# Another order of the instruction lists in a sandwich layer kernel, and attention outputs copied by ScalarE

## The chip, the cores and the metric

The kernel runs on one core of a Trainium2 chip. The metric is the device time of one launch in microseconds. Its engines are PE (TensorE), DVE (VectorE), ACT (ScalarE), POOL (GpSimd) and SP (SyncE); each works through its own list of instructions strictly in the order in which the program puts them down, and they wait for one another by semaphores.

## The reference

For each of 32 batch elements of 256 tokens by 128 channels, two residual blocks follow each other:

```
x = x + layernorm(attn(layernorm(x)))        # block A
x = x + layernorm(ffn(layernorm(x)))         # block B
attn: q = rms(x Wq); k = rms(silu(conv4(x Wk))); v = silu(conv4(x Wv))       16 heads of 64
      f = cumsum(log_sigmoid(x Wf + bf));  softmax(q k' / 8 + f_t - f_s, causal) v
      rms(out) * silu(x Wg) @ Wo
ffn:  h = rms(x); 16 heads of 8, causal softmax; x = x + (heads @ wo, first 32 channels zero)
      4 experts on rms(x): e0 gelu, e1 swiglu, e2 four layers, e3 three; best 2 of 4 by softmax gate
      x + weighted sum of experts (first 32 channels zero)
```

All in float32 at the borders. Inside, most products are made of two float16 parts of each operand ("hi" and "lo"), in three matmuls.

## The kernel before

**A software pipeline of batches.** Everything is unrolled over *segments* (here: periods). In one period five *blocks* of work run side by side, each for another batch: X (load, first layer norm, its transpose, gate logits, three of four value projections) is two batches ahead, A (the first attention) one, C (output projection of A, second layer norm, projection of the small attention) none, B (small attention, residual, routing, first expert layers of e1) one behind and E (the other experts, output) two behind (`BLOCKS_AHEAD`, L58). There are 36 periods; each block has work in 32 of them, and 28 have all five.

**Order by hand.** Each engine has one list, in the call `run(engine, stage, ...)`: POOL's at L724, ACT's at L927, DVE's at L1404, PE's at L1778. `run` (L391) puts all the stages of one period down in that order, then those of the next. There is no planner: the order of a list is the order on the engine, and a stage whose input is late stops all behind it.

**Banks.** PE writes to PSUM: two `work` banks, two score tiles of two banks and two `pv` banks. A ring (`Ring`, L83) hands the banks out in the order of the lists WORK, SPARE and SCORES (L45 to L55): PE may take a bank for a name when the engine that reads the name two places before has freed it. `take` (L1441) is that wait.

**The steps that the prediction speaks of.** *q00* to *q11*, *k00* to *k11*: projections by 128 tokens and 512 columns (L1466), a q of 3 matmuls, a k or v of 12 (four taps). ACT makes the tanh (L762), DVE the silu (L1094), which frees the bank. *v00* to *v10* are of block X, *v11* of block A; *g00* to *g11* the output gates. `cumulate` (L1505) sums the log gates along time, and waits for DVE's series: `gates` (L1040), ACT's exp (L781), `gates_log_first` (L1056, five operations), `gates_log_rest` (L1065, nine). POOL splits the sum in three (L603), SP moves it through DRAM to the rows of q2 and k2. `output_a` (L1592) is the output projection, behind it on DVE `stats_of_o`, `layernorm_o`, `stats_of_b`, `layernorm_b` (L1188 to L1225), each waiting for one inverse root of POOL (L597). `route_weights` (L1306) are 13 small operations of DVE. `turn_pads` (L1620) transposes the padded q and k of the small attention; `scores_b` and `values_b` are its pairs, ACT's exp is L803. k and q of A are transposed by units of two pairs (`k_unit`, `q_unit`, L1517), split in hi and lo by ACT (L787, L793) and DVE (L1147, L1151), and moved by DMA, k by SP, q by POOL (L692 to L700), into the stacked operands; the first attention step waits for these and for the decay rows. `attend_a(p)` does the scores of pair p (L1540 to L1542) and the values of pair p - 1 (L1557 to L1559), whose copy to `o_sb` is `copy_o` (L1156). POOL squares and gates the outputs (`square_o`, L642; `gate_o`, L654). `residual_b`, `normalize_b` (L1284: a sum, a wait for POOL, two scalings at L1289) lead to `turn_xf`; `turn_x` to `split_xT` (L1037). The gelu layers e2a, e3a, e0, e2b, e3b, e2c use the score tiles (ACT L891, L892; DVE L1342).

## Time and profile before

| What | us |
|---|---|
| median of 3 runs | 3249.41 |
| the three runs | 3216.35, 3249.41, 3250.9 |
| the profiled execution | 3211.25 |
| its span | 3209.5 |
| mean granted TensorE clock | 0.916 of full speed |
| busy: PE, PEld, DVE | 2694.1 (84%), 1832.8 (57%), 2408.0 (75%) |
| busy: ACT, POOL | 1487.2 (46%), 1198.0 (37%) |

Busy time of PE is that of pipelined matmuls: it overlaps the next one, so that a stretch of busy PE is not a stretch at its peak. The chain of work that ended last covers but 6% of the span here, so the page says little by it; the waits and windows of one period say more. PEclk is the share of full clock granted: 1.00 is 2.4 GHz, 0.50 is 1.2 GHz. "[0.67 <- DVE ...]" behind a row is the idle time before it and who ended it.

### The profile page before, as it was taken

How to read it: one execution, taken by the hardware profiler on the slowest of the kernel's cores; microseconds unless marked ns; L12 is line 12 of the kernel's file. 1: busy time of each engine (PE TensorE's matmuls, PEld its weight loads, DVE VectorE, ACT ScalarE, POOL GpSimd, SP SyncE). 2: the span in 40 equal slices, each digit the busy share in tenths (PEclk: the TensorE clock that was granted, in tenths of full speed). 3: DMA queues.
4: the chain of work that ended last, by engine and by line, in shares of the span. 5: the costliest groups of instructions: out<-in, count | busy, mean ns of one | idle time of the engine just before them, and what ended most of it. 6: DMA issues, size and time to landing. Idle time of an engine off the chain costs nothing. (4 is left out here: it accounts for less than half of the span.)

```text
span 3209.5 us, 60029 instructions
## 1 busy us (share of the span) xinstructions
PE 2694.1 (84%) x22080; PEld 1832.8 (57%) x22080; DVE 2408.0 (75%) x5922; ACT 1487.2 (46%) x2593; POOL 1198.0 (37%) x1761
## 2 busy tenths in 40 slices
PE   0788988888898888889888889888889898889875
PEld 0455555665665556656566656556666556656553
DVE  5577778787777877777777777787777777777754
ACT  0334554444555444455534455544445544455543
POOL 2344333334433343443333443334343333443321
PEclk9999999999999999899989899999889888899987
DMA  3111110111111011111011111101111101111100
GB/s 112 46 44 45 46 36 20 40 44 46 47 45 35 19 44 44 46 46 43 25 29 44 46 46 43 32 21 46 44 46 45 37 14 45 45 46 43 31 16 6
DMA packets 125114, 128.43 MB, mean 40 GB/s; under 512 B 30484, under 2 KB 111768, under 8 KB 124568
## 3 DMA queue, kind: packets, MB, share of 16 engines
q1 hardware_dynamic: 100248, 74.22, 8.4%
q0 software_dynamic: 24576, 50.38, 6.4%
q8 instruction: 178, 2.92, 0.4%
q14 instruction: 112, 0.92, 0.1%
HBM read 18.85 MB, written 4.98 MB: 7 GB/s over the span
## 5 line engine op out<-in xcount | busy, mean ns | idle before, releaser
L803 ACT ACTIVATE probs<-scores 128x768 f32<-128x768 f32 x512 | 402.3, 813 | 291.7 <-PE scores L1542 252.1
L626 POOL TENSOR_TENSOR o_sb<-arena 128x512 f32<-128x512 f32 x128 | 132.9, 1038 | 628.5 <-DVE arena L1094 628.5
L762 ACT ACTIVATE tanh_a<-work 128x512 f32<-128x512 f32 x256 | 152.9, 597 | 425.4 <-PE work L1466 422.3
L1466 PE MATMUL work<-w_k,xh 128*128 128x512 f16 x1024 | 305.2, 380 | 36.3 <-DVE arena L1094 36.3
L1094 DVE SCALAR_TENSOR_TENSOR arena<-tanh_a,work 128x512 f32<-128x512 f32 x256 | 173.0, 685 | 177.2 <-ACT tanh_a L762 177.2
L1540 PE MATMUL scores<-arena 128*128 128x256 f16 (+1 forms) x1024 | 264.9, 268 | 2.8 <-DMA arena<-o_sb 2.8
L1541 PE MATMUL scores<-q,k 70*128 70x256 f16 (+3 forms) x1024 | 254.9, 269 | 0.0
L692 POOL DMA_DIRECT2D q<-o_sb x128 | 69.5, 543 | 446.9 <-ACT o_sb L793 446.7
L1557 PE MATMUL pv<-vs,probs 128*128 128x65 f32 x1024 | 227.0, 309 | 3.0 <-ACT probs L803 2.8
L1558 PE MATMUL pv<-vs,probs 128*128 128x65 f32 x1024 | 227.7, 309 | 0.0
L1559 PE MATMUL pv<-vs,probs 128*128 128x65 f32 x1024 | 226.3, 307 | 0.0
L1542 PE MATMUL scores<-mask,identb 128*128 128x128 bf16 x1024 | 222.2, 237 | 0.0
L1517 PE MATMUL work<-ident,arena 128*128 128x128 f32 x1024 | 170.5, 294 | 51.2 <-DVE o_sb L1151 23.6
L1151 DVE SCALAR_TENSOR_TENSOR o_sb<-work,w_col,o_sb 128x256 f16<-128x256 f32 x256 | 112.1, 479 | 134.7 <-ACT o_sb L793 133.6
L1466 PE MATMUL work<-w_k,xl 128*128 128x512 f16 x512 | 194.0, 379 | 0.0
L1557 PEld LDWEIGHTS pv<-vs,probs 128*128 128x128 f32 x1024 | 186.9, 228 | 5.2 <-ACT probs L803 3.1
L1558 PEld LDWEIGHTS pv<-vs,probs 128*128 128x128 f32 x1024 | 185.5, 226 | 0.0
L1466 PEld LDWEIGHTS work<-w_k,xh 128*128 128x128 f16 x1024 | 93.6, 98 | 159.3 <-DVE arena L1094 61.0
L1559 PEld LDWEIGHTS pv<-vs,probs 128*128 128x128 f32 x1024 | 184.0, 224 | 0.0
L1466 PE MATMUL work<-w_v,xh 128*128 128x512 f16 x512 | 180.9, 440 | 0.0
L642 POOL TENSOR_TENSOR arena<-o_sb 128x512 f32<-128x512 f32 (+1 forms) x96 | 127.2, 1325 | 142.9 <-DVE o_sb L1161 142.9
L1147 DVE TENSOR_TENSOR arena<-work,arena 128x512 f16<-128x512 f32 x128 | 88.4, 691 | 119.1 <-ACT arena L787 119.1
(334 smaller groups left out, 7310.0 us busy)
## 6 DMA issues: line engine op xcount, KB each, us to landing
arena<-arena SPq DMA_DIRECT2D x512, 64.0 KB, 2.3
arena<-o_sb POOLq DMA_DIRECT2D x512, 64.0 KB, 2.2
k<-arena SPq DMA_DIRECT2D x256, 64.0 KB, 2.1
q<-o_sb POOLq DMA_DIRECT2D x256, 64.0 KB, 2.0
x_load<-in_L_attn_x SPq DMA_DIRECT2D x32, 128.0 KB, 2.1
x_keep<-in_L_attn_x SPq DMA_DIRECT2D x32, 128.0 KB, 2.1
out<-x_keep SPq DMA_DIRECT2D x32, 128.0 KB, 1.8
arena<-in_L_attn_kconv_w SPq DMA_DIRECT2D x1, 2048.0 KB
```

The source lines that it names most:

```text
L626: pool.tensor_tensor(ksq[:, t, lo:lo + HALF], ks[:, t, lo:lo + HALF], ks[:, t, lo:lo + HALF], ALU.mult).then_inc(k_squared.sem, 1)
L762: act.activation(tanh_a[:, n % 2, :], bank[:], ACT.Tanh, scale=0.5).then_inc(tanh_kg.sem, 1)
L803: act.activation(probs[kept][:], score_banks[slot][:, :, 0:3 * P], ACT.Exp).then_inc(scores_read[slot], 1)
L1094: dve.scalar_tensor_tensor(out=dst, in0=th, scalar=1.0, in1=src, op0=ALU.add, op1=ALU.mult)\
L1466: last = pe.matmul(out_ap, lhs(a, j), rhs(b, j), start=start and n == 0, stop=stop and n == total - 1)
L1517: last = pe.transpose(bank[:, i * T + t * P:i * T + (t + 1) * P], src[:, t, c * P:(c + 1) * P], ident[:])
L1540: pe.matmul(dst, k1[:, i, p, keys], q1[:, i, p, toks], start=True, stop=False)
L1541: pe.matmul(dst, k2[rows[i], i, p, keys], q2[rows[i], i, p, toks], start=False, stop=False)
L1542: last = pe.matmul(score_banks[slot][:, i, cols.start:cols.start + P], identb[:], mask[:], start=False, stop=True)
L1557: pe.matmul(bank[:, 0, i, :], pr[:, 0:P], keys[0], start=True, stop=True)
L1558: pe.matmul(bank[:, 1, i, :], pr[:, P:T], keys[0], start=True, stop=False)
L1559: last = pe.matmul(bank[:, 1, i, :], pr[:, T:T + P], keys[1], start=False, stop=True)
```

## The change

It reorders all four lists and two bank rings. The transposes of the pads and their copies by ACT go from block C at the end of a period to block B near the start of the next. `gates_log_first` and `gates_log_rest` go from block X at the end of a period to block A in the next, behind `layernorm_b`; `cumulate` goes from behind k00 to behind k10, and `take_cum` and POOL's `split_cum` follow. Pairs of the small attention and expert layers stand among the key projections, k11 and v11 are cut in two halves. `normalize_b` is cut in a sum (`sum_x2`) and a scaling, and moves up ahead of `finish`; POOL's `square_x2` goes ahead of `rstd_f`. The transposes of x and xf and the gate logits go behind the last attention pair. `copy_o` moves from DVE to ACT. The float32 buffer of e2c is another. The lists after ("..." for what is left out; the lists before stand above or in the removed lines):

```diff
...
-WORK = ([("A", "q00"), ("A", "k00"), ("A", "cum"), ("A", "k01"), ("A", "q01"), ("A", "k10"), ("A", "q10"), ("A", "k11"),
-         ("A", "q11"), ("C", "qk")]
+WORK = ([("A", "q00"), ("A", "k00"), ("B", "kpT"), ("B", "qpT"), ("A", "k01"), ("A", "q01"), ("A", "k10"), ("A", "cum"),
+         ("A", "q10"), ("A", "k11"), ("A", "q11"), ("C", "qk")]
...
-        + [("B", "oB0"), ("B", "oB1"), ("A", "kT3"), ("A", "qT3"), ("B", "aT"), ("E", "down0"), ("E", "down1"),
-           ("B", "wo0"), ("B", "wo1"),
-           ("A", "g00"), ("A", "g01"), ("A", "g10"), ("A", "g11"), ("X", "xT"), ("X", "gate_logits"),
-           ("B", "xfT"), ("B", "route"), ("B", "e1a"), ("B", "e1b"), ("X", "v00"), ("X", "v01"), ("C", "kpT"), ("C", "qpT")])
...
-SPARE = [("C", "attn_out"), ("B", "outB0"), ("C", "hT"), ("A", "v11"), ("B", "outB1"), ("C", "vv"), ("X", "v10")]
+        + [("B", "oB0"), ("B", "oB1"), ("A", "kT3"), ("A", "qT3"), ("B", "aT"), ("B", "wo0"), ("B", "wo1"),
+           ("E", "down0"), ("E", "down1"), ("A", "g00"), ("A", "g01"), ("A", "g10"), ("A", "g11"), ("X", "xT"), ("B", "xfT"),
+           ("X", "gate_logits"), ("B", "route"), ("B", "e1a"), ("B", "e1b"), ("X", "v00"), ("X", "v01")])
+
+SPARE = [("C", "attn_out"), ("B", "outB0"), ("C", "hT"), ("B", "outB1"), ("A", "v11"), ("C", "vv"), ("X", "v10")]
...
-                  "e2c": in_tanh[1]}
+                  "e2c": in_region[0]}
...
-            run(pool, square_k(0, 0), ("A", split_cum), ("C", rstd_o), ("C", rstd_b), square_k(0, 1), ("E", swiglu_lo),
-                square_k(1, 0), square_k(1, 1), ("C", square_b), ("C", weight_q),
+            run(pool, square_k(0, 0), ("C", rstd_o), ("C", rstd_b), square_k(0, 1), ("E", swiglu_lo), square_k(1, 0),
+                ("A", split_cum), square_k(1, 1), ("C", square_b), ("C", weight_q),
...
-                ("A", lambda s: stack_q(s, 3)), ("C", norm_b), ("E", rstd_f), ("X", rstd_a), ("B", square_x2),
+                ("A", lambda s: stack_q(s, 3)), ("C", norm_b), ("B", square_x2), ("E", rstd_f), ("X", rstd_a),
...
-                ("A", lambda s: gate_o(s, 1)), ("B", route), ("A", lambda s: square_o(s, 2)), ("A", lambda s: gate_o(s, 2)))
+                ("A", lambda s: gate_o(s, 1)), ("A", lambda s: square_o(s, 2)), ("A", lambda s: gate_o(s, 2)), ("B", route))
...
-                    if 4 <= n < 6 and "E" in seg.offset:
-                        act.wait_ge(hid_lo.sem, seg.of(hid_lo, LO_PARTS.index(("e0", "e2c")[n - 4]) + 1))
+                    if n == 4 and "E" in seg.offset:
+                        act.wait_ge(hid_lo.sem, seg.at("E", hid_lo, LO_PARTS.index("e0") + 1))
...
+            def copy_o(seg, p):
+                act.wait_ge(*multiplied(seg, f"A{p}"))
+                src = out_banks[p % 2][:, 0:4 * (DH + 1)].rearrange("p (t h d) -> p t (h d)", t=TT, h=2)
+                dst = o_sb[:, :, 2 * p:2 * p + 2, :].rearrange("p t h d -> p t (h d)")
+                act.activation(dst, src, ACT.Copy).then_inc(o_copied.sem, 1)
...
+            run(act, project_q("q00"), tanh_kg_of("k00"), ("B", copy_k_pads), ("B", copy_q_pads), tanh_kg_of("k01"),
+                attend_b(0, 1), project_q("q01"), tanh_kg_of("k10"), attend_b(2, 3), ("C", copy_hT), project_q("q10"),
+                attend_b(4, 5), ("B", lambda s: copy_outT_b(s, 0)), attend_b(6, 7), ("E", fetch_gelu), gelu_of("e2a", h2a),
+                gelu_of("e3a", h3a), tanh_kg_of("k11"), project_q("q11"), gelu_of("e0", h0), gelu_of("e2b", h2b),
+                ("B", lambda s: copy_outT_b(s, 1)), ("C", copy_qk), gelu_of("e3b", h3b), turn("kT", k_turned, 0),
+                turn("qT", q_turned, 0), gelu_of("e2c", h2c), ("A", lambda s: tanh_of_v(s, 3)), ("E", fetch_exp),
+                turn("kT", k_turned, 1), turn("qT", q_turned, 1), ("C", copy_v), attend_a(0), turn("kT", k_turned, 2),
+                turn("qT", q_turned, 2), attend_a(1), copy(0), turn("kT", k_turned, 3), turn("qT", q_turned, 3), attend_a(2), copy(1),
+                ("B", copy_aT), attend_a(3), copy(2), attend_a(4), copy(3), attend_a(5), copy(4), tanh_kg_of("g00"), tanh_kg_of("g01"), attend_a(6), copy(5), tanh_kg_of("g10"),
+                tanh_kg_of("g11"), attend_a(7), copy(6), ("X", copy_xT), ("B", copy_xfT), ("X", gate), ("B", tanh_e1), copy(7), ("B", hi_e1),
+                ("B", keep), v_unit(0), ("B", route), v_unit(1), v_unit(2), ("A", turned_y))
...
-                dve.wait_ge(gate_log.sem, seg.of(gate_log, n))
+                dve.wait_ge(gate_log.sem, seg.at("A", gate_log, n))
...
-                    dve.tensor_copy(dst, src).then_inc(o_copied.sem, 1)
...
-            def normalize_b(seg):
+            def sum_x2(seg):
                 dve.wait_ge(x2_squared.sem, seg.of(x2_squared, 1))
                 dve.tensor_reduce(ss_f[:], x2_sq[:], X, ALU.add).then_inc(x2_summed.sem, 1)
+
+            def normalize_b(seg):
...
+            run(dve, silu_kg("k00"), sum_qk("q", 0, 0), ("E", route_weights), ("C", stats_of_o), sum_qk("k", 0, 0),
+                ("C", layernorm_o), ("C", stats_of_b), silu_kg("k01"), ("C", layernorm_b), ("A", gates_log_first),
+                sum_qk("k", 0, 1), sum_qk("q", 0, 1), ("A", gates_log_rest), silu_kg("k10"), ("C", split_hT), sum_qk("q", 1, 0),
+                ("A", take_cum), sum_qk("k", 1, 0), gelu_lo("e2a", h2a), gelu_lo("e3a", h3a), silu_kg("k11"),
+                sum_qk("q", 1, 1), sum_qk("k", 1, 1), ("A", root_qk), ("A", lambda s: scale_qk(s, 0)), gelu_lo("e2b", h2b),
+                turn("kT", k_turned, 0), turn("qT", q_turned, 0), ("A", lambda s: scale_qk(s, 1)), silu_v(3),
+                turn("kT", k_turned, 1), turn("qT", q_turned, 1), gelu_lo("e0", h0), gelu_lo("e3b", h3b),
+                turn("kT", k_turned, 2), turn("qT", q_turned, 2), gelu_lo("e2c", h2c), ("B", outputs_b),
+                turn("kT", k_turned, 3), turn("qT", q_turned, 3), ("C", root_b), ("B", residual_b), 
+                ("E", lambda s: mix(s, (0, 1, 2, 3))), ("B", sum_x2), ("E", stats_of_out), ("X", stats_x),
+                ("B", normalize_b), ("E", finish), silu_kg("g00"), silu_kg("g01"), ("X", layernorm_x),
+                silu_kg("g10"), silu_kg("g11"), ("X", split_xT), ("B", split_xfT), ("A", lambda s: sum_o(s, 0)),
+                ("X", gates), ("B", route), ("A", lambda s: sum_o(s, 1)), ("B", swiglu), ("A", lambda s: sum_o(s, 2)),
+                ("A", root_o), ("A", scale_o), silu_v(0), silu_v(1), ("C", pads), silu_v(2), ("C", first_norm), ("A", split_y))
...
-                    pe.wait_ge(ready.sem, seg.of(ready, 1))
+                    pe.wait_ge(ready.sem, seg.at("B", ready, 1))
...
-                    pe.wait_ge(*used(segments[seg.n - 1], "kpT"))
-                    pe.wait_ge(*used(segments[seg.n - 1], "qpT"))
+                    pe.wait_ge(*used(seg, "kpT"))
+                    pe.wait_ge(*used(seg, "qpT"))
...
-            run(pe, project_a("q00", "k00"), ("A", cumulate), scores_of_b(0, 1), ("C", output_a), project_a("k01", "q01"),
-                scores_of_b(2, 3), values_of_b(0), project_a("k10"), ("C", turn_h), project_a("q10", "k11", "q11"),
-                scores_of_b(4, 5), project_b("qk", 0, 2 * D), values_of_b(1), scores_of_b(6, 7), on_x("e2a", l1),
-                on_x("e3a", e3d, P), project_v(3), values_of_b(2), values_of_b(3),
-                k_unit(0), on_x("e0", up0), q_unit(0), deeper("e2b", l2, "e2a", h2a), project_b("vv", 2 * D, 3 * D),
-                k_unit(1), deeper("e3b", e3u, "e3a", h3a), q_unit(1), deeper("e2c", l3, "e2b", h2b), k_unit(2), q_unit(2),
-                attend_a(0), ("B", turn_values_b), k_unit(3), attend_a(1), q_unit(3), ("B", turn_out), attend_a(2),
-                ("E", experts_down), attend_a(3), ("B", output_b), attend_a(4), project_a("g00", "g01"),
-                attend_a(5), project_a("g10", "g11"), ("X", turn_x), attend_a(6), ("X", gate_logits), ("B", turn_xf),
-                attend_a(7), ("B", route), gate_of_x("e1a", up1), gate_of_x("e1b", up2), attend_a(8),
-                project_v(0), project_v(1), project_v(2), ("C", turn_pads), ("A", turn_y))
+            run(pe, project_a("q00", "k00"), ("B", turn_pads), ("C", output_a), project_a("k01"), scores_of_b(0, 1),
+                project_a("q01", "k10"), ("A", cumulate), scores_of_b(2, 3), values_of_b(0), ("C", turn_h), project_a("q10"),
+                scores_of_b(4, 5), values_of_b(1), taps_of("k11", 0, 2), scores_of_b(6, 7), on_x("e2a", l1), on_x("e3a", e3d, P),
+                taps_of("k11", 2, 4), project_a("q11"), on_x("e0", up0), deeper("e2b", l2, "e2a", h2a), values_of_b(2),
+                values_of_b(3), project_b("qk", 0, 2 * D), deeper("e3b", e3u, "e3a", h3a), taps_of("v11", 0, 2), k_unit(0),
+                q_unit(0), deeper("e2c", l3, "e2b", h2b), taps_of("v11", 2, 4), k_unit(1), q_unit(1),
+                project_b("vv", 2 * D, 3 * D), attend_a(0), k_unit(2), q_unit(2), attend_a(1), ("B", turn_values_b),
+                k_unit(3), q_unit(3), attend_a(2), ("B", turn_out), attend_a(3), ("B", output_b), ("E", experts_down),
+                attend_a(4), attend_a(5), project_a("g00", "g01"), attend_a(6), project_a("g10", "g11"), attend_a(7),
+                ("X", turn_x), ("B", turn_xf), ("X", gate_logits), ("B", route), gate_of_x("e1a", up1), gate_of_x("e1b", up2),
+                attend_a(8), project_v(0), project_v(1), project_v(2), ("A", turn_y))
...
```

## Rows read from the trace of the kernel before

**Rows 1.** Windows of three stages: length, busy time per engine, PEclk, DMA.
```profile
1660.68:1702.36 41.68, 37.74 (x322) 21.15 (x319) 33.01 (x74) 27.36 (x49) 15.83 (x24) 1.00 0.13 33
1702.36:1737.30 34.94, 27.32 (x275) 24.21 (x273) 26.34 (x73) 13.40 (x24) 18.52 (x28) 0.94 0.26 68
1737.30:1755.32 18.02, 17.77 (x100) 10.96 (x101) 14.49 (x36) 5.38 (x10) 2.37 (x3) 0.73 0.00 1
```

**Rows 2.** One line, L1081: duration min/median/max, first and last start.
```profile
L1081 DVE TENSOR_SCALAR xn<-work x32: 402/403/404, 108.7 to 3007.1; 16x256 f32<-16x256 f32 x32
```

**Rows 3.** What PE waited for, 1660.68 to 1755.32: total, times, longest.
```profile
PE work L1466 <- DVE xl L1037: 3.8, 1, 3.8
PE work L1466 <- DVE arena L1094: 1.4, 2, 0.7
PE work L1674 <- DVE arena L1147: 1.2, 1, 1.2
...
PE work L1454 <- DVE arena L1094: 0.9, 1, 0.9
```

**Rows 4.** Timeline of PE: start, length, instruction, idle before.
```profile
1666.16 2.85 PE L1598 MATMUL pv<-wo_a,arena 128*128 128x128 f16 x48
1668.85 0.59 PE L1466 MATMUL work<-w_k,xh 128*128 128x512 f16 x2
...
1671.44 0.59 PE L1466 MATMUL work<-w_q,xh 128*128 128x512 f16 x2
...
1672.09 0.49 PE L1640 MATMUL scores<-mask,identb 128*128 128x384 bf16 x2
...
1675.01 0.61 PE L1466 MATMUL work<-w_k,xh 128*128 128x512 f16 x2 [0.67 <-DVE arena L1094]
```

**Rows 5.** Timeline of DVE: the chain to the b layer norm.
```profile
1664.82 0.69 DVE L1094 SCALAR_TENSOR_TENSOR arena<-tanh_a,work 128x512 f32<-128x512 f32 x1 [1.05 <-ACT tanh_a L762]
1665.42 0.40 DVE L1081 TENSOR_SCALAR xn<-work 16x256 f32<-16x256 f32 x1
...
1675.48 2.16 DVE L1224 TENSOR_SCALAR flow_b<-x,mv_b,b 128x128 f32<-128x128 f32 x2 [0.53 <-POOL b L665]
1677.57 0.67 DVE L1119 TENSOR_REDUCE root_qk<-arena 128x8 f32<-128x512 f32 x1
```

**Rows 6.** Timeline of DVE: the gate series.
```profile
1743.48 0.17 DVE L1059 TENSOR_SCALAR f<-f 128x32 f32<-128x32 f32 x1
...
1745.90 0.18 DVE L1063 TENSOR_SCALAR f<-f 128x32 f32<-128x32 f32 x1
...
1754.20 1.54 DVE L1069 SCALAR_TENSOR_TENSOR f<-f 128x32 f32<-128x32 f32 x7
```

**Rows 7.** Windows around the longest wait of PE, and one of the period before.
```profile
1728.97:1732.76 3.79, 0.00 (x1) 0.03 (x1) 3.79 (x4) 0.00 (x0) 3.23 (x2) 1.00 0.00 0
1733.30:1742.89 9.59, 9.34 (x55) 8.10 (x53) 7.91 (x19) 2.94 (x7) 2.12 (x3) 0.50 0.01 3
1742.89:1746.70 3.81, 3.81 (x10) 1.33 (x11) 3.39 (x7) 0.00 (x0) 2.17 (x2) 0.50 0.00 0
1607.50:1610.40 2.90, 2.90 (x19) 2.57 (x19) 0.91 (x2) 0.79 (x2) 1.01 (x2) 0.50 0.61 168
```

**Rows 8.** One line, L1289, over the run: min/median/max.
```profile
L1289 DVE TENSOR_SCALAR xf<-x,xf x32: 281/1911/2204, 403.6 to 3178.4; 128x128 f32<-128x128 f32 x32
```

**Rows 9.** Groups by line: busy, mean ns, idle before.
```profile
L1161 DVE COPY o_sb<-pv 128x260 f32<-128x260 f32 x256 | 107.2, 419 | 48.1 <-PE pv L1559 48.1
...
L835 ACT ACTIVATE vb<-pv 128x256 f32<-128x256 f32 x32 | 12.3, 384 | 22.3 <-PE pv L1615 22.3
```

**Rows 10.** Timeline of POOL: first and last DMA of a turned query.
```profile
1695.96 0.62 POOL L692 DMA_DIRECT2D q<-o_sb  x1 [8.13 <-ACT o_sb L793]
...
1698.62 0.52 POOL L700 DMA_DIRECT2D arena<-o_sb  x1
```

**Rows 11.** DMA issues, part 6 of the page: KB, us to landing.
```profile
arena<-o_sb POOLq DMA_DIRECT2D x512, 64.0 KB, 2.2
```

More of the change, by code:

```diff
@@ L877, in gelu @@
                 bank, slot = filled(seg, name)
-                before_it = {"e2b": "e2a", "e3b": "e3a"}.get(name)
+                before_it = {"e2b": "e2a", "e3b": "e3a", "e2c": "e2b"}.get(name)
                 if before_it:
@@ L884, in gelu @@
                     act.wait_ge(o_gated.sem, seg.at("C", o_gated, 3))
-                if name in ("e0", "e2c"):
+                if name == "e0":
                     earlier = segments[seg.n - 1]
                     if "A" in seg.offset:
-                        act.wait_ge(*used(seg, {"e0": "k10", "e2c": "v11"}[name]))
+                        act.wait_ge(*used(seg, "k10"))
                     elif "A" in earlier.offset:
-                        act.wait_ge(*used(earlier, {"e0": "g10", "e2c": "g11"}[name]))
+                        act.wait_ge(*used(earlier, "g10"))
                 act.activation(gelu32[name][:, 0:cols], bank[:, 0:cols], ACT.Gelu).then_inc(hid_hi.sem, 1)
@@ L925, in attend_a @@
                 return "A", lambda s: attention_a(s, steps)
-            run(act, project_q("q00"), tanh_kg_of("k00"), attend_b(0, 1), tanh_kg_of("k01"), project_q("q01"), attend_b(2, 3),
-                tanh_kg_of("k10"), ("C", copy_hT), project_q("q10"), tanh_kg_of("k11"), project_q("q11"), attend_b(4, 5), ("C", copy_qk), ("B", lambda s: copy_outT_b(s, 0)),
-                attend_b(6, 7), ("E", fetch_gelu), gelu_of("e2a", h2a), gelu_of("e3a", h3a),
-                ("A", lambda s: tanh_of_v(s, 3)), ("B", lambda s: copy_outT_b(s, 1)), turn("kT", k_turned, 0),
-                gelu_of("e0", h0), turn("qT", q_turned, 0), gelu_of("e2b", h2b), ("C", copy_v), turn("kT", k_turned, 1),
-                gelu_of("e3b", h3b), turn("qT", q_turned, 1), gelu_of("e2c", h2c), ("E", fetch_exp), turn("kT", k_turned, 2),
-                turn("qT", q_turned, 2), attend_a(0),
-                turn("kT", k_turned, 3), attend_a(1), turn("qT", q_turned, 3), ("B", copy_aT), attend_a(2, 3),
-                attend_a(4), tanh_kg_of("g00"), tanh_kg_of("g01"),
-                attend_a(5), tanh_kg_of("g10"), tanh_kg_of("g11"), ("X", copy_xT), attend_a(6),
-                ("X", gate), ("B", copy_xfT), attend_a(7), ("B", tanh_e1), ("B", route), ("B", hi_e1), ("B", keep),
-                v_unit(0), v_unit(1), v_unit(2), ("C", copy_k_pads), ("C", copy_q_pads), ("A", turned_y))
@@ new lines, in copy @@
+            def copy(p):
+                return "A", lambda s: copy_o(s, p)
+            run(act, project_q("q00"), tanh_kg_of("k00"), ("B", copy_k_pads), ("B", copy_q_pads), tanh_kg_of("k01"),
[9 more added lines that the diff above has]
+                ("B", keep), v_unit(0), ("B", route), v_unit(1), v_unit(2), ("A", turned_y))
@@ L1154, in split_turned @@
                     last.then_inc(work_freed[slot], 1)
-            def copy_o(seg, pairs):
-                for p in pairs:
-                    dve.wait_ge(*multiplied(seg, f"A{p}"))
-                    src = out_banks[p % 2][:, 0:4 * (DH + 1)].rearrange("p (t h d) -> p t (h d)", t=TT, h=2)
-                    dst = o_sb[:, :, 2 * p:2 * p + 2, :].rearrange("p t h d -> p t (h d)")
-                    dve.tensor_copy(dst, src).then_inc(o_copied.sem, 1)
             def sum_o(seg, part):
@@ L1399, in turn @@
                 return "A", lambda s: split_turned(s, name, dst, units)
-            def copy(*pairs):
-                return "A", lambda s: copy_o(s, pairs)
-            run(dve, silu_kg("k00"), ("A", take_cum), sum_qk("q", 0, 0), ("E", route_weights), ("C", stats_of_o),
-                sum_qk("k", 0, 0), ("C", layernorm_o), ("C", stats_of_b), silu_kg("k01"), ("C", layernorm_b),
-                sum_qk("q", 0, 1), sum_qk("k", 0, 1), silu_kg("k10"), ("C", split_hT), sum_qk("q", 1, 0),
-                silu_kg("k11"), sum_qk("k", 1, 0), sum_qk("q", 1, 1), sum_qk("k", 1, 1), ("A", root_qk),
-                ("A", lambda s: scale_qk(s, 0)), ("A", lambda s: scale_qk(s, 1)), gelu_lo("e2a", h2a), gelu_lo("e3a", h3a),
-                turn("kT", k_turned, 0), turn("qT", q_turned, 0), silu_v(3), gelu_lo("e2b", h2b),
-                turn("kT", k_turned, 1), turn("qT", q_turned, 1), gelu_lo("e0", h0), turn("kT", k_turned, 2),
-                turn("qT", q_turned, 2), gelu_lo("e3b", h3b), ("B", outputs_b), turn("kT", k_turned, 3), turn("qT", q_turned, 3),
-                gelu_lo("e2c", h2c), copy(0), ("C", root_b), copy(1), ("E", lambda s: mix(s, (0, 1, 2, 3))),
-                ("E", stats_of_out), copy(2), ("X", stats_x), ("B", residual_b), ("E", finish), copy(3),
-                silu_kg("g00"), silu_kg("g01"), ("X", layernorm_x), copy(4), silu_kg("g10"), silu_kg("g11"),
-                ("B", normalize_b), ("X", split_xT), copy(5), ("X", gates), ("C", pads), ("B", split_xfT),
-                ("A", lambda s: sum_o(s, 0)), copy(6), ("C", first_norm), ("B", route),
-                ("B", swiglu), ("A", lambda s: sum_o(s, 1)), copy(7), ("X", gates_log_first), ("A", lambda s: sum_o(s, 2)),
-                ("A", root_o), ("A", scale_o), silu_v(0), silu_v(1), silu_v(2), ("X", gates_log_rest), ("A", split_y))
```

2 lines of the change are left out of this document (1 added, 1 removed).

## The prediction

> **What bounds the kernel now.** I read in this order: the page's busy shares (PE 84%, DVE 75%, ACT 46%, POOL 37%), then one steady period cut into three stages with its TensorE clock, then the list of what PE waited for in it, then PE's, DVE's and POOL's timelines. A period runs from the first query projection (q00) of one batch to that of the next. The period from 1660.68 takes 94.64 us in three stages [rows 1]: *projections* (to the first attention scores of A) 41.68, *attention* (to the end of the eighth pair's step) 34.94, *tail* 18.02. Over the run, 31 such periods last from 108.7 to 3007.1, 93.5 us each [rows 2]. PE is the engine that never has slack for long: adding the starts of its groups at full clock I get about 74.3 us of issue in a period. The rest of the 94.64 is waits (about 12 us, the longest 3.8 us before the gate logits [rows 3]), small gaps, and a half clock: a granted share of 0.94 over 34.94 us is 2.1 us lost, 0.73 over 18.02 us is 4.9 us lost [rows 1]. DVE works 73.8 us of the same 94.64 [rows 1], so it is nearly as full: where an instruction of DVE stands in its queue decides when PE may go on. At full clock the old period would be 94.64 - 7.0 = 87.6 us.
>
> What I look for is therefore not work removed. The change removes none of PE's, and moves eight copies off DVE. It is an order, and I lay the new order out by hand, with t = 0 at q00.
>
> **1. Start of the period: a wait at the cumulative sum.** Before, DVE had the logarithm series of the gates at the end of the period, and PE took the cumulative sum (cum) as its third step. Now `gates_log_first`, two sums and `gates_log_rest` stand behind `layernorm_b`, and PE's `cumulate` stands behind k10. PE runs in order, so everything behind cum waits for the series.
> - DVE's chain of before, from the first silu's start to the end of `layernorm_b`: 1664.82 to 1677.57, 12.75 us; the cum copy in it (0.33 of issue) moves out: 12.4 [rows 5]. It has its length from work on DVE itself (routing weights, two layer norms), which nobody shortened.
> - Added behind it: the first five gate steps took 2.6 us beside POOL's products, but POOL should have run out of work here and I take 1.2 us, the price of the steps that come after them (below); the bounds are 1.0 and 2.6 [rows 6]. Two sums of 0.6 are 1.2. The other nine steps cost 0.22 each (seven in 1.54), 2.0 [rows 6]. Chain: 12.4 + 1.2 + 1.2 + 2.0 = 16.8 us.
> - It starts at about t = 4.3: q00 and k00 are 0.65 + 2.59 on PE [rows 4], the tanh is 0.6 on ScalarE, and DVE has the last split of the old batch until about then. So cum can start at t = 21.2.
> - PE's work from the end of k00 (t = 3.24) to cum: pads 0.9, output of A 2.69, k01 2.59, a score pair 1.39, q01 0.65, k10 2.59, together 10.8 [rows 4], ready at t = 14.1. PE therefore stands 7.1 us in three pieces: 1.1 before the second pad transpose (it needs the bank of k00, whose silu ends 1.5 us after k00), 1.5 before k10 (bank of k01; before, 0.67 [rows 4]), and **4.4 us in one piece before cum**. Before, the two waits for silu in this stage were 1.4 us together [rows 3].
>
> **2. From cum to the first attention scores.** Before, from k10's start to these scores was 1675.01 to 1702.36, 27.35 us [rows 1, 4]. Now k10 (2.59) is done, but cum 0.75, a score pair 1.39 and its values 0.8 stand behind: 27.7. The bare waits of this part grow: the root and scaling of q and k start later than PE's expert layers run out, then PE has no query left, and after the turned q0 POOL must issue six DMAs of 0.52 each and the last lands 2.2 us after [rows 10, 11], 5.3 us with little PE work left behind it, where the experts' deeper layers stood before. I take 1.5 us more: 29.2 (bounds 27.7 and 31). First scores at t = 50.4 against 41.7 before.
>
> **3. Attention.** Before 34.94 [rows 1]. It loses the 3.8 us wait for the transposed x, which stood on DVE behind `normalize_b` [rows 3]. That step took 1.9 us for a 128x128 multiply where the shortest took 0.28 [rows 8], while POOL squared and gated; it moves up ahead of `finish`, with its POOL step ahead of the output's, where POOL has only tiny operations, and x, xf and the gate logits are turned after the last pair. The wait before the transpose of x (0.9) and those for the b outputs and turned keys (1.2, and smaller ones below it) shrink as well [rows 3], with about 0.9 of the residual's; the half clock (2.1) goes if the stretch is dense. In come two units (0.9), out go three small steps (0.65). 34.94 - 3.8 - 0.9 - 2.0 - 0.9 - 2.1 + 0.9 - 0.65 = 25.5. Bounds: 25.5 and 31 (half the waits stay, and the low clock too).
> That gain hangs on the contention. The Trainium skill, SBUF - State Buffer, section "Who interferes with whom", says that a DVE operation in a two-port mode and GpSimd block each other for a whole instruction; the row agrees (0.28 to 2.20 us [rows 8]). By the page, too, the step is short in its new place; if it were not, it would be 3 us longer a period.
>
> **4. Tail.** Before 18.02, 13.1 at full clock [rows 1]. The pads (0.9) leave and the three small steps (0.65) come: 12.9. But now `gate_logits`, `route`, e1a and e1b each need a bank or operand from DVE, and DVE has two splits (0.4 each), a 1.2 us sum and the gate's four operations (about 2.1) in its queue ahead of the routing: some 3.5 us of waits in four pieces (bounds 1.5 and 5). 16.4.
>
> **5. Pieces that cost nothing.** The eight copies: DVE 0.42 each [rows 9] less, ScalarE 0.38 each by its nearest row, a 128x256 copy from PSUM [rows 9], bounds 0.38 and 0.6. ScalarE works 46 of 95 us; each copy stands behind an exp that precedes it by a pair, and a value step needs only the copy of two pairs ago, so 3.1 us of ScalarE lie beside PE. Were this cover gone, a copy would cost 0.4 a pair. SP's decay rows leave later (t = 29 to 34) but are needed at 50. The e2c buffer now waits for e2b's split, long done; the silu of g01 loses a wait that was long over. POOL's cum split stands before the fourth square, which comes 6 us later. POOL's `route` behind the last gate step: bounds 0 and 0.5; I take 0, its reader is in the next period.
>
> **Sum at full clock**: 21.2 + 29.2 + 25.5 + 16.4 = 92.3, plus 0.3 by which DVE's last split of the old batch comes later than in my start: 92.6 us, against 87.6 before.
>
> **6. The clock.** The wait of 3.79 us in the tail of attention was followed by 13.4 us at half clock: 0.50 from 1733.3, though PE was busy all the time, until 3.8 us into the dense value projections [rows 7]. A wait of 4.4 us before cum should do the same, and behind it stand score pairs and values, then half of k11, about as dense: I price it at 5 us (bounds 0 and 6.7). That stretch, unlike before, lies ahead of the chain to the first attention. The four small waits of the tail may lower it again: 3 us, and I take a third, 1. So 98.6. The Trainium skill, TensorE: Matmul & The Clock Gate, section "What's actually happening", calls the low clock the default, which activity releases; the rows agree in direction, and by it too the cum wait is no harmless one.
>
> **Sum.** 98.6 - 93.5 = +5.1 us a period, times 31 = +158 us on 3211.25, the profiled execution (span 3209.5): 3369. That execution is 1.2% below the median shown (3249.41), which itself comes from one run at 3216 and two at 3250. On the median it would be 3407; I forecast 3390.
>
> **The rivals.**
> - *A, forecast*: the wait at cum and its low clock. 3390, own range 3310 to 3450. Chance 0.55.
> - *B, worse*: the tail's four waits lower the clock in every period (+2), and the attention keeps half its waits (+2.5). 103.1 us, +298 on 3211: about 3500; with one of the two, 3450. For it: the period before had a low clock from 1607.5 on too [rows 7], with only waits of 1.2 us and less ahead of it. Against: the attention is dense. Chance 0.16.
> - *C, even*: the low clock after cum lasts 2 us instead of 10, and costs 1: 93.6 to 94.6, 3215 to 3260. Chance 0.11.
> - *D, faster*: DVE gets through its chain sooner or PE arrives later, so that cum waits under 2 us; then the low clock of before has no successor at all. The mechanism is the removed 3.8 us wait plus 7.0 us of half clock; its place is the end of attention. Period 92.6 - 2.4 + 0.8 = 91.0, -2.5 x 31 = -78: 3133 to 3175. It decides once the piece before cum is below about 2.5 us. For it: the wait removed is the longest there is, and was there every period. Against: the chain of 16.8 us has nothing in it that is waiting. Chance 0.18.
> - That the change does not do what it says: the copies are in ScalarE's list in place of DVE's, nothing else is conditional; no chance worth a number.
>
> A measurement of this kernel can tell about 1% from no change (32 us). Slower by more: A, B, 0.71; within: C, 0.11; faster: D, 0.18. The range reaches from D's upper end to between B's two values, 3170 to 3490, and leaves about 0.1 at each end.
>
> **What would show it.** PE's wait list gains a line at cum, released by DVE's last gate step, of 4 to 5 us a period (130 us in all); the half clock moves from the tail of attention to just behind it. The wait on the split of x (112 us in all) is gone, and `normalize_b` has steps of 0.3 us. The first attention scores stand near 50 us of the period and the last pair ends 25 to 26 us later. It is wrong if the wait at cum is under 2 us, or if the granted clock rises above 0.95.

## The result and the profile after

The changed kernel is slower, by about 2%: 3298.81 us median (3281.73 to 3301.18, 4 runs) against 3232.88 us for the kernel before (3214.12 to 3250.9, 4 runs). The ratio is 1.0194, with a 95% interval of 1.0122 to 1.0266. The sign and the mechanism are those of the forecast; the size is less than half of it (66 us by the medians, 158 forecast from the traces), and the prediction was wrong in size. The profiled execution took 3281.73 us, span 3280.0, mean granted clock 0.912. The ratios here and below count fast runs alone; in e1 to e4 the kernel before also had slower ones (to 3254.09 us), so its median of 3224.51 lies above what those ratios compare with.

The waits of PE over the whole run (total, times, longest), the three costliest of the steady state and the one that [rows 3] led with:

```profile
PE work L1506 <- DVE f L1080: 136.1, 32, 4.4
PE work L1515 <- DVE arena L1146: 93.7, 58, 5.1
PE scores L1538 <- DMA arena<-o_sb: 65.4, 31, 5.2
...
PE work L1464 <- DVE xl L1044: 31.8, 32, 2.4
```

The first line is the cumulative sum waiting for the last operation of the gate series: 4.3 us in each of 32 periods. The second is the transposes of k and q waiting for DVE's scaling, the third the first attention scores waiting for the stacked q. The wait for the split of x has fallen from 3.8 us to 1.0 us a period.

The same three stages of one period as in [rows 1], by windows (length, busy time and count of PE, PEld, DVE, ACT and POOL, granted clock, DMA share, GB/s):

```profile
1608.27:1661.82 53.55, 43.56 (x330) 23.09 (x327) 32.73 (x83) 28.72 (x49) 14.58 (x21) 0.87 0.08 20
1661.82:1688.03 26.21, 25.26 (x270) 22.62 (x271) 18.51 (x58) 15.36 (x29) 15.93 (x28) 1.00 0.38 101
1688.03:1706.99 18.96, 16.72 (x94) 10.37 (x94) 13.86 (x35) 5.42 (x13) 6.13 (x6) 0.82 0.00 1
```

The first stage is 12 us longer than 41.68, the attention 8.7 us shorter than 34.94, the tail about 1 us longer. The clock lost sits in the first stage now (0.87), where it was 1.00, and not in the attention (1.00, before 0.94).

Cutting the first stage at the sum shows the order of things:

```profile
1608.27:1628.62 20.35, 14.54 (x120) 8.00 (x118) 16.48 (x55) 8.51 (x13) 5.07 (x6) 0.97 0.01 1
1628.62:1661.82 33.20, 29.02 (x210) 15.09 (x210) 16.25 (x29) 20.21 (x36) 9.51 (x15) 0.81 0.12 31
```

Up to the sum DVE is busy 16.5 of 20.35 us, and PE stands 5.8 us of them in three pieces; behind it the clock is at 0.81.

PE's timeline at the two places (start, length, instruction, idle before):

```profile
1613.24 0.61 PE L1626 MATMUL work<-ident,q_pad 128*128 128x128 f16 x8 [1.12 <-DVE arena L1101]
...
1621.46 0.60 PE L1464 MATMUL work<-w_k,xh 128*128 128x512 f16 x2 [0.29 <-DVE arena L1101]
...
1628.62 1.01 PE L1506 MATMUL work<-tri,f 128*16 128x256 f32 x2 [4.40 <-DVE f L1080]
```

And DVE's timeline, the chain that answers to [rows 5, 6]:

```profile
1612.41 0.69 DVE L1101 SCALAR_TENSOR_TENSOR arena<-tanh_a,work 128x512 f32<-128x512 f32 x1 [1.37 <-ACT tanh_a L761]
...
1624.03 0.17 DVE L1066 TENSOR_SCALAR f<-f 128x32 f32<-128x32 f32 x1
...
1626.48 1.54 DVE L1076 SCALAR_TENSOR_TENSOR f<-f 128x32 f32<-128x32 f32 x7
...
1628.28 0.19 DVE L1080 SCALAR_TENSOR_TENSOR f<-f 128x32 f32<-128x32 f32 x1
1628.39 0.68 DVE L1101 SCALAR_TENSOR_TENSOR arena<-tanh_a,work 128x512 f32<-128x512 f32 x1
```

From the first silu to the end of the series (L1080, which releases the sum) are 16.1 us, of them 11.6 to its first operation.

For all steady periods (those that start between 350 and 2850 us of each trace, 23 to 27 of them) I cut PE's timeline at q00, at the first scores and at the end of the eighth pair, and took the mean of each stage. "PE waits" is PE's idle time in pieces over 0.15 us; "not granted" is length times one minus the granted clock, in the three stages. This table also holds the experiments below. All but the medians in us a period; the windows shown are single periods, and those of one trace differ (92.4 to 99.2 us in the kernel before, 94.5 to 101.8 in the changed one).

| kernel | median us | period | to first scores | attention | tail | PE waits | not granted |
|---|---|---|---|---|---|---|---|
| before | 3224 to 3233 | 95.3 | 41.4 | 36.6 | 17.3 | 11.9 | 0.0 + 4.3 + 3.3 |
| after | 3298.81 | 97.2 | 52.6 | 26.2 | 18.5 | 13.6 | 4.9 + 0.3 + 3.0 |
| e1 series back | 3090.18 | 90.7 | 45.3 | 26.5 | 18.9 | 10.0 | 0.9 + 0.8 + 2.6 |
| e2 wait filled | 3189.43 | 94.1 | 49.4 | 26.5 | 18.2 | 10.2 | 0.5 + 0.8 + 2.6 |
| e3 copies on DVE | 3300.09 | 97.4 | 52.1 | 26.9 | 18.4 | 13.7 | 4.7 + 0.5 + 3.0 |
| e4 before, copies on ACT | 3124.75 | 92.1 | 41.5 | 34.4 | 16.3 | 12.1 | 0.0 + 3.1 + 1.6 |
| e5 before, series moved | 3427.95 | 102.4 | 49.8 | 35.3 | 17.3 | 16.6 | 5.0 + 2.5 + 4.3 |
| e6 before, wait filled | 3206.82 | 95.0 | 41.4 | 34.0 | 19.6 | 10.7 | 0.0 + 1.2 + 3.2 |
| e7 old start, new end | 3019.26 | 88.7 | 41.5 | 27.4 | 19.8 | 8.8 | 0.0 + 0.8 + 2.8 |
| e8 e1, tail filled | 3134.05 | 92.5 | 45.8 | 26.9 | 19.9 | 10.3 | 2.2 + 0.4 + 0.9 |
| e9 e7, copies on DVE | 3119.62 | 92.2 | 41.7 | 27.4 | 23.2 | 11.9 | 0.2 + 0.0 + 3.7 |
| e10 e7, gates first | 3026.17 | 88.7 | 41.5 | 26.7 | 20.6 | 8.6 | 0.0 + 0.0 + 3.4 |

### The profile page after: what moved, and what is told of

Its sections match the earlier page's. It is cut to its first block and busy times, and to the rows that moved or that the text cites. A ratio compares the mean times of both kernels' runs of the same rounds, so it can differ in the third digit from the quotient of the medians.

```text
span 3280.0 us, 60030 instructions
## 1 busy us (share of the span) xinstructions
PE 2700.4 (82%) x22080; PEld 1790.4 (55%) x22080; DVE 2133.8 (65%) x5666; ACT 1582.1 (48%) x2849; POOL 1195.3 (36%) x1761
## 5 line engine op out<-in xcount | busy, mean ns | idle before, releaser
L1464 PE MATMUL work<-w_k,xh 128*128 128x512 f16 x1024 | 305.2, 380 | 15.4 <-DVE arena L1101 11.9
L1538 PE MATMUL scores<-arena 128*128 128x256 f16 (+1 forms) x1024 | 244.1, 249 | 69.4 <-DMA arena<-o_sb 65.4
L1539 PE MATMUL scores<-q,k 70*128 70x256 f16 (+3 forms) x1024 | 232.1, 251 | 0.0
L1344 DVE TENSOR_TENSOR hid<-arena,hid 128x512 f16<-128x512 f32 x128 | 87.8, 686 | 217.2 <-ACT hid L897 217.2
L1556 PE MATMUL pv<-vs,probs 128*128 128x65 f32 x1024 | 210.6, 289 | 0.0
L1557 PE MATMUL pv<-vs,probs 128*128 128x65 f32 x1024 | 210.0, 289 | 0.0
L1555 PE MATMUL pv<-vs,probs 128*128 128x65 f32 x1024 | 208.5, 288 | 0.0
L1515 PEld LDWEIGHTS work<-ident,arena 128*128 128x128 f32 x1024 | 123.3, 152 | 153.6 <-DVE arena L1146 118.1
L1540 PE MATMUL scores<-mask,identb 128*128 128x128 bf16 x1024 | 203.6, 223 | 0.0
L812 ACT ACTIVATE o_sb<-pv 128x260 f32<-128x260 f32 x256 | 99.4, 388 | 207.3 <-PE pv L1557 207.3
L653 POOL TENSOR_TENSOR arena<-o_sb,arena 128x512 f32<-128x512 f32 (+1 forms) x96 | 145.0, 1510 | 121.9 <-DVE arena L1101 121.9
L1555 PEld LDWEIGHTS pv<-vs,probs 128*128 128x128 f32 x1024 | 168.3, 207 | 1.6
L1556 PEld LDWEIGHTS pv<-vs,probs 128*128 128x128 f32 x1024 | 168.1, 206 | 0.0
```

The lines of the kernel that those rows point to most:

```text
L653: pool.tensor_tensor(y.rearrange("p t (h d) -> p t h d", d=DH)[:, :, hh, :], num, gate, ALU.mult)\
L1464: last = pe.matmul(out_ap, lhs(a, j), rhs(b, j), start=start and n == 0, stop=stop and n == total - 1)
L1515: last = pe.transpose(bank[:, i * T + t * P:i * T + (t + 1) * P], src[:, t, c * P:(c + 1) * P], ident[:])
L1538: pe.matmul(dst, k1[:, i, p, keys], q1[:, i, p, toks], start=True, stop=False)
L1539: pe.matmul(dst, k2[rows[i], i, p, keys], q2[rows[i], i, p, toks], start=False, stop=False)
L1540: last = pe.matmul(score_banks[slot][:, i, cols.start:cols.start + P], identb[:], mask[:], start=False, stop=True)
```

## The experiments

Each was run with the kernel before beside it; the ratios are to that. Where two experiments, or one and the changed kernel (3298.81 us), are set against each other, it is by their medians, also across jobs (each on another chip); the kernel before had medians of 3224 to 3233 us in all of them. In e2, e6 and e8 added matmuls do work that nobody reads.

**e1: the series put back, the rest of the change kept.**

```diff
...
-                ... ("C", layernorm_b), ("A", gates_log_first),
-                sum_qk("k", 0, 1), sum_qk("q", 0, 1), ("A", gates_log_rest), silu_kg("k10"), ...
+                ... ("C", layernorm_b),
+                sum_qk("k", 0, 1), sum_qk("q", 0, 1), silu_kg("k10"), ...
...
-                ... ("B", swiglu), ("A", lambda s: sum_o(s, 2)),
+                ... ("B", swiglu), ("X", gates_log_first), ("X", gates_log_rest),
+                ("A", lambda s: sum_o(s, 2)),
```

> The changed kernel with one thing put back: DVE runs the gate series (gates_log_first and gates_log_rest) in block X at the end of the period again, in the hole behind swiglu where it waits for POOL, and no longer behind layernorm_b. cumulate stays behind k10. In the changed kernel PE waited 4.4 us a period at the cumulative sum and had 4.7 us a period less clock from there to the first attention scores. Theory (the series is the whole cost of the stage): both go, the first scores come at 44 to 46 us of the period instead of 52.5, the period falls from 97.2 to about 89, and the kernel to about 3040 us, faster than both. Rival (the stage is bound by a chain of ScalarE and DVE in any case, so the wait comes back at the transposes of k and q): the wait at the sum goes, those at the transposes grow by as much, the period stays above 95 and the time above 3200.

Measured: 3090.18 us, ratio 0.9631 (0.9553 to 0.9708), 209 us less than the changed kernel. The wait at the sum is gone, PE's waits fall by 3.6 us a period and the clock not granted by 3.9. The first scores come at 45.3 us, and the waits at the scaled k and q (93 us in all) and for the stacked q (68 us) stay as they were, so the rival is out. The theory holds, but gave a little too much (a period of 90.7 instead of 89): 7.3 us went from the first stage, and the tail grew by 0.4, for in some periods the last transpose now waits for the scaled outputs (33.3 us in all, 7.9 in the changed kernel). The windows of one period:

```profile
1522.21:1567.53 45.32, 39.70 (x329) 21.94 (x327) 31.36 (x74) 28.32 (x49) 14.56 (x21) 0.96 0.09 24
1567.53:1593.71 26.18, 25.26 (x270) 22.62 (x271) 18.51 (x58) 15.33 (x29) 15.90 (x28) 1.00 0.38 101
1593.71:1612.79 19.08, 16.83 (x95) 10.30 (x95) 16.87 (x47) 5.43 (x13) 6.13 (x6) 0.82 0.01 1
```

In this period the tail has DVE busy for 16.87 us where the changed kernel has 13.86, and is as long: DVE did the series in a hole of 3.3 us, in which it waited for POOL.

**e2: the wait filled with matmuls, the order kept.**

```diff
                 bank, full = take(seg, "cum")
+                for _ in range(16):
+                    pe.matmul(bank[:], xh[:, 0:P], proj["q"][:, 0, 0, 0:HALF], start=True, stop=True)
                 pe.wait_ge(gate_log.sem, seg.at("A", gate_log, gate_log.per))
```

> The changed kernel with 16 more matmuls of 128x512 (3.5 us at full clock) ahead of the wait for the gate series at the cumulative sum; they write to the bank that the sum then overwrites, and nothing reads them. PE's wait of 4.4 us becomes work, the order stays. Theory (half of what the moved series costs is the clock that falls in the wait): the clock stays at full level to the first scores, the wait left at the sum is about 0.8 us, and the period is 3.5 to 4.5 us shorter, some 3160 us. Rival (the low clock lies beside waits of the chain and costs little): same time within 1%, with the waits at the transposes longer by what the clock gives.

Measured: 3189.43 us, ratio 0.9934 (0.9893 to 0.9975), 109 us less than the changed kernel with 16 x 32 matmuls more in it. The sum starts at the same time (20.3 us into the period), but the clock stays:

```profile
1563.08:1612.70 49.62, 41.56 (x345) 22.80 (x343) 33.78 (x86) 29.61 (x52) 14.86 (x22) 1.00 0.09 22
```

By the table, 4.4 us of clock a period come back in this stage, 4.3 over the period, and 3.1 us of time, less than the 3.5 to 4.5 expected. So the half clock behind the wait cost about as much as the wait: of the 6.5 us between the changed kernel and e1, 3.1 are this, the other 3.4 the wait and what followed from it.

**e3: the copies on DVE in the new order.** `copy_o` is DVE's again, in the list:

```diff
...
+                turn("kT", k_turned, 3), turn("qT", q_turned, 3), copy(0), ("C", root_b), copy(1), ("B", residual_b), copy(2),
...
+                ... ("E", stats_of_out), ("X", stats_x), copy(3), ("B", normalize_b), ("E", finish), copy(4), ...
+                ... ("X", layernorm_x), copy(5), ..., silu_kg("g11"), copy(6), ..., ("B", swiglu), copy(7), ...
```

> The changed kernel with the eight copies of the first attention's outputs on DVE again, each where ScalarE had it relative to the steps around. Theory (the copies lie beside PE in either place): within 0.7% of the changed kernel. Rival (DVE is as full as PE there, so 8 copies of 0.42 us put themselves in front of the silus of the gates and the splits of x): 2 us a period, 60 us, slower than the changed kernel.

Measured: 3300.09 us (3274.19 to 3308.98), ratio 1.0314 (1.0214 to 1.0413): the changed kernel's time. As expected, the copies' place is worth nothing there that these runs could tell.

**e4: the copies on ScalarE in the old order.** `copy_o` as in the change, each behind the exp of the next pair, and gone from DVE's list:

```diff
-                turn("kT", k_turned, 3), attend_a(1), turn("qT", q_turned, 3), ("B", copy_aT), attend_a(2, 3),
+                turn("kT", k_turned, 3), attend_a(1), copy(0), turn("qT", q_turned, 3), ("B", copy_aT), attend_a(2), copy(1),
+                attend_a(3), copy(2),
...
```

> The kernel before with that one part of the change: the eight copies on ScalarE, each behind the exp of the next pair. Theory: the wait of 3.8 us for the split of x stands on normalize_b, whose two scalings stay beside POOL's squares, so only the one or two copies of 0.4 us in that chain go: 0 to 0.8 us a period, 3205 to 3235 us. Rival (the copies were in DVE's way): 2 to 3 us a period, about 3150 us.

Measured: 3124.75 us, ratio 0.9744 (0.9671 to 0.9816), 3.2 us a period. My theory is refuted. The rival had the size, but not as it would have worked: PE's waits have the same sum (12.1 and 11.9 us; the one for the split of x 112.2 us in all, in both). The sum hides a shift. The two waits before the small attention's output (L1685) fall from 29.6 to 10.9 us in all, so there the copies were in DVE's way; the wait of the pads' transposes for the last silu (L1628) grows by more. Before:

```profile
PE work L1685 <- DVE x L1378: 14.9, 14, 2.5
PE work L1685 <- DVE flow_b L1378: 14.7, 15, 1.9
PE work L1628 <- DVE vs L1094: 14.6, 10, 1.5
```

In e4:

```profile
PE work L1628 <- DVE vs L1104: 41.7, 29, 3.0
...
PE work L1685 <- DVE x L1381: 5.5, 14, 2.5
PE work L1685 <- DVE flow_b L1381: 5.4, 16, 1.9
```

What the tables show as the gain is clock, 2.9 us more of it granted a period, in the attention and in the tail:

```profile
1576.09:1610.11 34.02, 27.07 (x275) 24.02 (x273) 24.06 (x67) 15.72 (x30) 18.36 (x28) 0.95 0.28 72
1610.11:1626.39 16.28, 15.03 (x100) 9.73 (x100) 14.01 (x36) 6.23 (x12) 2.40 (x3) 0.90 0.00 1
```

In the steady periods of the kernel before, the stretch at half clock at the end of the attention took 13.7 us in 18 of 26 and 3.4 to 10.2 in the others, and 12 of the 26 had one or two more earlier in the attention. In all 27 steady periods of e4 it took 6.8 or 10.2 us, once a period. Why the low stretches are fewer and shorter when the sum of the waits is the same, no run tells.

**e5: the series moved, all else as before.** The moved lines are those of the change: `gates_log_first` and `gates_log_rest` in block A behind `layernorm_b`, `cumulate` behind k10, `take_cum` and `split_cum` behind it:

```diff
...
-            run(pe, project_a("q00", "k00"), ("A", cumulate), scores_of_b(0, 1), ...
+            run(pe, project_a("q00", "k00"), scores_of_b(0, 1), ..., project_a("k10"), ("A", cumulate), ...
```

> The kernel before with that one part of the change: the gate series behind layernorm_b in block A, the cumulative sum behind k10, its copy and its split accordingly; all else as before, copies on DVE too. Theory: PE reaches the sum at about 17 us of the period and DVE ends the series at about 20.5, so a wait of 3.5 to 4.5 us a period stands there, with 4 to 5 us of lost clock behind it, and the four us of DVE that leave the tail give back 1 to 2: the period goes from 95.3 to about 102, the time to 3400 or more. Rival (the wait and the clock loss only trade places with those of the attention stage, which were there before): within 1% of the kernel before.

Measured: 3427.95 us, ratio 1.0588 (1.0534 to 1.0642), every steady period 102.4 us, as the theory had it. This is the forecast's mechanism alone, and its price: 7.1 us a period. PE's waits lead with it (total, times, longest):

```profile
PE work L1509 <- DVE f L1073: 136.3, 32, 4.4
PE work L1467 <- DVE xl L1037: 112.4, 30, 3.8
PE work L1467 <- DVE xn L1081: 55.3, 32, 1.7
```

The third line is a part of it that I had not listed: k11 waits for the bank of the sum, which DVE now copies later.

**e6: the long wait of the kernel before filled.**

```diff
                 bank, full = take(seg, "gate_logits")
+                for _ in range(16):
+                    pe.matmul(bank[:], ident16[:], proj["q"][:, 0, 0, 0:HALF], start=True, stop=True)
```

> The kernel before with 16 more matmuls of 128x512 (3.5 us at full clock) ahead of the wait for the split of x at the gate logits, into the bank that the logits overwrite. Theory: the clock loss of 4.2 us in the attention stage and most of the 3.3 us in the tail come from this wait; with it filled the period goes from 95.3 to 88 to 90, about 3020 us. Rival (the tail's chain over DVE and POOL sets the end in any case): 3150 us or more.

Measured: 3206.82 us, ratio 0.9911 (0.9884 to 0.9939). The theory falls, the rival holds. The attention gets 3.1 us of clock back and is 2.6 us shorter, but the tail is 2.3 us longer with the same clock; waits have grown in it: for the split of xf (50.8 us in all, 2.3 before) and for the router's bank (27.4 us, 3.6 before). Here the low clock lay beside DVE's own chain, and was almost free.

**e7: the old start, the new end.** The projections and the first three pairs of the attention are in the old order, the later pairs and the tail in that of the change, with the copies on ScalarE and with the pads and the series in the tail. DVE's list from there on:

```diff
...
+                gelu_lo("e2c", h2c), ("C", root_b), ("B", residual_b), ("E", lambda s: mix(s, (0, 1, 2, 3))),
+                ("B", sum_x2), ("E", stats_of_out), ("X", stats_x), ("B", normalize_b), ("E", finish),
+                silu_kg("g00"), silu_kg("g01"), ("X", layernorm_x), silu_kg("g10"), silu_kg("g11"),
+                ("X", split_xT), ("B", split_xfT), ("A", lambda s: sum_o(s, 0)), ("X", gates), ("B", route),
+                ("A", lambda s: sum_o(s, 1)), ("B", swiglu), ("C", pads), ("X", gates_log_first),
+                ("A", lambda s: sum_o(s, 2)), ("A", root_o), ("A", scale_o), silu_v(0), silu_v(1), silu_v(2),
+                ("C", first_norm), ("X", gates_log_rest), ("A", split_y))
```

> The start of the period as before (cumulative sum behind k00, series at the end of the period, pads at its end), the attention and the tail in the new order (normalize_b early, the transposes of x and xf and the gate logits behind the last pair, copies on ScalarE). If the three stages add up, the period is 41.5 + 26.3 + 18.5 to 20 (the pads and the series are in the tail again) = 86.3 to 88, and the time 2960 to 3010 us. Rival (DVE, with the series and the pads in the tail, delays the scaled outputs and the split before the next projections): a wait before the last transpose or in the start takes 3 us or more, 3080 us.

Measured: 3019.26 us, ratio 0.9327 (0.9279 to 0.9375): the fastest version, faster than both kernels. The theory holds, 9 us above its range: the period is 88.7 us where the stages added up to 86.3 to 88. Against e1 the old start is worth 3.8 us a period, and attention and tail cost 0.9 each. The parts of it (pads, halves of k11 and v11, the e2c buffer) were not tried one by one. One period:

```profile
1578.16:1619.51 41.35, 37.76 (x322) 21.14 (x319) 33.35 (x78) 27.56 (x49) 15.92 (x24) 1.00 0.13 33
1619.51:1647.95 28.44, 26.03 (x264) 23.17 (x262) 16.20 (x54) 14.95 (x27) 14.65 (x26) 0.94 0.33 83
1647.95:1667.52 19.57, 16.22 (x110) 10.32 (x110) 17.28 (x46) 6.90 (x15) 6.14 (x6) 0.91 0.01 1
```

**e8: the tail's waits filled, on e1.** The series is at the end again here. Six matmuls of 128x512 ahead of the gate logits' wait, four ahead of the router's, in their banks.

```diff
+                for _ in range(6):        # gate_logits; range(4) in route
+                    pe.matmul(bank[:], ident16[:], proj["q"][:, 0, 0, 0:HALF], start=True, stop=True)
```

> The changed kernel with the series back at the end (e1_series_back), and 6 + 4 more matmuls of 128x512 (2.2 us) ahead of the gate logits' and the router's waits. Theory: the short waits of the tail (1.0, 0.8 and 0.4 us) lower the clock behind them, at 2.6 us a period; filled, the tail goes from 18.9 to 17.5 or less and the period from 90.7 to about 89. Rival (the tail is bound by DVE's and POOL's chain to the scaled outputs): the waits move to the last transpose, and the period stays or grows by up to 1 us.

Measured: 3134.05 us, ratio 0.9685 (0.9626 to 0.9744), 44 us more than e1. The tail's lost clock falls from 2.6 to 0.9 us, and the tail grows by 1.0 us: the last transpose now waits for the scaled outputs in every period, 92.5 us in all against 33.3 in e1. The rival holds, though the period grew by 1.8 us and not by 1 at most. The first stage also lost more clock than in e1 (2.2 against 0.9); why, stays open.

**e9: e7 with the copies on DVE**, in the places of e3.

```diff
...
-                ("A", lambda s: sum_o(s, 1)), ("B", swiglu), ("C", pads), ("X", gates_log_first),
+                ("A", lambda s: sum_o(s, 1)), ("B", swiglu), copy(7), ("C", pads), ("X", gates_log_first),
...
```

> e7_old_start_new_end with the eight copies on DVE again. In the kernel before, the copies on ScalarE gave 100 us; in the changed kernel they gave nothing. Theory (the 100 us were clock, won because the low stretch behind the wait for the split of x came shorter; with that wait gone there is nothing to win): within 1% of 3019 us. Rival (DVE is the bound of the end and the changed kernel only hid it behind its other waits): 60 us or more slower than e7.

Measured: 3119.62 us, ratio 0.9632 (0.9586 to 0.9678), 100 us more than e7; the rival holds. Of the 3.5 us a period 3.4 are in the tail, where the pads' transposes wait for DVE's silu:

```profile
PE work L1631 <- DVE vs L1095: 100.1, 30, 4.8
```

In e7 the same wait is

```profile
PE work L1630 <- DVE vs L1104: 22.3, 13, 4.5
```

**e10: e7 with `gates` and `route` ahead of `sum_o(0)`.**

```diff
-                ("X", split_xT), ("B", split_xfT), ("A", lambda s: sum_o(s, 0)), ("X", gates), ("B", route),
+                ("X", split_xT), ("B", split_xfT), ("X", gates), ("B", route), ("A", lambda s: sum_o(s, 0)),
```

> e7_old_start_new_end with DVE's gate operations and routing ahead of its first sum over squared outputs (1.2 us). PE waits 0.8 and 0.3 us a period there for banks that DVE frees behind that sum. Theory: these waits go, and with them some of the 2.8 us of clock lost in the tail: 1 to 2 us a period, about 2980 us. Rival (the sum is due as well, for the scaled outputs and the last transpose): no gain, within 0.5%.

Measured: 3026.17 us, ratio 0.9362 (0.9322 to 0.9401), 7 us above e7 and e7's time within the intervals. No gain, as the rival said.

## Why the prediction was right in sign and wrong in size

**Step 1, the wait at the sum: right.** 4.4 us in one piece before cum, 1.1 before the second pad: the rows say 4.40 and 1.12. The piece before k10 was 0.29 instead of 1.5, and the sum came at 20.35 instead of 21.2, since DVE's chain was 16.1 us instead of 16.8. Shown by e1 and e5: both ways, the moved series with its wait is the largest cost in the change, 6.5 to 7.1 us a period.

**Step 2, to the first scores: right within its bounds.** 29.2 plus 5 of clock was forecast; it is 32.2, of it 4.3 of clock. The waits for the scaled k and q (2.9 us a period) and the stacked q (2.1 us) are there.

**Step 3, attention: right.** 25.5 forecast, 26.2 measured, the low clock gone from it. That rested on `normalize_b`, which now takes 0.28 us a piece, against 1.91 in [rows 8]; in the period shown it runs at 1680.3, where POOL has operations of 128x2 only, and POOL's square of the outputs starts at 1682.0:

```profile
L1291 DVE TENSOR_SCALAR xf<-x,xf x32: 253/279/286, 410.2 to 3248.4; 128x128 f32<-128x128 f32 x32
```

**Step 4, tail: mis-sized by its clock.** 16.4 and 1 of clock forecast, 18.5 measured, of it 3.0 us not granted: without the clock it is 0.9 shorter than laid out (in the period shown the waits are 2.1 us, in three pieces of 0.9, 0.8 and 0.4, not 3.5), and the clock costs three times what I took. e8 shows on e1 that these short waits lower it. That was a part of rival B and should have been in the sum. In e1 taking this clock back gained nothing, as DVE and POOL set the end of the tail; whether it would gain in the changed kernel, where DVE has 3 us less to do in the tail, no run shows.

**Step 5, copies at nothing: right here, and only here.** ScalarE's copy took 0.39 us (forecast 0.38), the row of after that answers to [rows 9]:

```profile
L812 ACT ACTIVATE o_sb<-pv 128x260 f32<-128x260 f32 x256 | 99.4, 388 | 207.3 <-PE pv L1557 207.3
```

e3 confirms zero for the changed kernel. But e4 shows 2.6% and e9 100 us for the same eight copies where DVE has the series in its tail. That the move of the series out of the tail made the holes which the copies would have needed fits all three, but no run has these two changes alone.

**The sum: the step that failed.** "98.6 - 93.5 = +5.1 us a period" set a laid-out steady period against the mean of all 31 intervals of [rows 2], which holds the short periods of the filling pipeline. The steady periods of before are 95.3. The same row of after gives 95.94 us between the first and the last start, over 31:

```profile
L1088 DVE TENSOR_SCALAR xn<-work x32: 401/402/404, 119.3 to 3093.5; 16x256 f32<-16x256 f32 x32
```

Like with like, it is 97.2 against 95.3 or 95.9 against 93.5, +1.9 or +2.4, and 2.4 x 31 = 76 us, the 70 us of the spans within the ends. Of the 3.2 us that I had too much, 1.8 are this baseline and 1.4 the layout (0.85 at the sum, 2.0 behind it and 0.3 of carry, less 0.7 and 1.1 in attention and tail). Against 95.3 my layout would have said +3.3 us a period, about 102 us. The period of 94.64 that I had read in [rows 1], next to one of 99.03 that I had not weighed, should have been the measure. That the layout ended within 1.4 us is partly luck: its errors of 3.1 us too much and 1.8 too little cancelled in part.

**Rivals.** A's range began at 3310 and was missed by 11 us; its mechanism is what happened. D's mechanism (removed wait and clock) is real, and the attention is 10 us shorter, but it was in my sum already; B's clock in the tail came, without its other half.

## What to carry to other kernels

Where every engine has a fixed list and two are nearly full, lay the new list out from measured durations, resource by resource: of three waits ahead of the sum two came out to a tenth of a microsecond. Then measure the old side in the same way, steady period against steady period, not a mean that includes filling and draining. And price a small operation's place by what its engine does around it in that version: the same eight copies were worth nothing in e3 and 100 us in e9.
